# A gated delta-rule attention layer with a routed MLP on eight cores: the spread decays as one GpSimd select instead of two products

## The chip, the cores and the metric

One Trainium2 chip (trn2), all 8 cores, the same program on each. A core has TensorE (matmuls; its weight loads are shown apart), VectorE, ScalarE, GpSimd and SyncE (which issues the DMAs). The metric is the device time of the slowest core in microseconds (us).

## What is computed

The reference is one transformer layer over x of 4 x 1024 x 256: gated delta-rule attention with 32 value heads and 16 key heads, layernorm, a mixture of 8 experts with the top 2 chosen, layernorm. What the change touches is the decay g of the attention:

```python
beta = jax.nn.sigmoid(b)                              # b = x @ W_b, a = x @ W_a
g = -jnp.exp(A_log) * jax.nn.softplus(a + dt_bias)    # one number per row and value head
def step(S, inp):                                     # over the 1024 rows
    qt, kt, vt, gt, bt = inp
    S = S * jnp.exp(gt)[..., None, None]
    kv_mem = jnp.einsum('bhk,bhkv->bhv', kt, S)
    delta = (vt - kv_mem) * bt[..., None]
    S = S + kt[..., None] * delta[:, :, None, :]
    return (S, jnp.einsum('bhk,bhkv->bhv', qt, S))
```

The kernel doesn't go row by row. It takes chunks of 128 rows, and within a chunk it needs, for each pair of rows j and i, the decay between them: the exponential of the sum of the g of the rows after j up to i.

## The kernel before, in words

**Work.** Each pair of cores has one batch entry; each core computes the attention's output for 512 rows ("own" rows), and the keys and states of the 512 rows before them ("pre" rows; zeros on the first core of a pair). For each of the 16 key heads there are two groups of work, pre and own, so 32 groups g. A group has 4 chunks and 2 value heads, that is 8 units of 128x128.

**Stages.** `build_prepare` splits x into a rounded high and a low part, computes beta and g for all rows and heads and writes tables; `build_attention` runs the 32 groups; `build_moe` runs the experts. In the attention each engine follows an order written out by hand (`ORDER`, line 74): a list of named parts with which of two groups and which lag, run once a round (`run_pipeline`, line 150), one round for a head, 58.6 us of the trace. Parts A are projection, convolution and transposes; D are decays; B are key matrices and the blockwise inverse; L and F carry the state over the chunks of pre and own rows; O writes the output; W splits the next weights. Engines meet through semaphores alone; every engine issues in order.

**The decays.** For half p of a group (4 units), GpSimd writes a tile `spread` (line 500: 128 partitions, 2 parts, 4 units, 128 columns, fp32r): the upper triangle (`consts["upto"]`, 1 where column i is at or past row j) times the g of row j (`spread_decays`, line 1302, parts S_0 and S_1). Part 0 has g's high bits, part 1 the rest, so that the fast fp32r matmul loses nothing. TensorE sums it over the rows with a constant triangle as weights (`decay_sums`, line 731, parts D_0 and D_1; its matmuls are on line 739), ScalarE takes the exponential with log beta as bias (`decays`, line 981, its instructions on line 992), GpSimd zeroes the other triangle with a select over 128x1024 (`mask_decays`, line 1316, select on line 1320), VectorE multiplies it with the key products (line 1151), GpSimd sets the diagonal with another select (line 1327) and makes the first inverse (`pair_inverse`, line 1335), which TensorE transposes (line 763). There is one `spread` tile, and GpSimd may write it for the next half only when TensorE has read it: `wait(pool, decay_sum[1 - p], g + p)`, line 1306. TensorE's D_p waits for `g_spread[p]` (line 732).

**The order around it.** GpSimd, for a group: S_0, some parts of the output and of the norms (O_sum on lines 1362 to 1366, A_r on lines 1294 and 1298), products with keys (`decay_keys`, line 1351), splits of weights (line 1284), a cast into `inv_t` (line 1343), S_1, a product with keys, D_1 (the mask), B_kk (the diagonal), B_round (the first inverse), O_gate (line 1358). TensorE has D_0, then projections, an inverse level, transposes (line 712), then D_1.

**The tables.** At the end of `build_prepare`, VectorE copies g's high part, low part and log beta into `tab_b[P, 3, HK, NCHUNK, REP]`, three copies of 128x256 on line 467. The stage ends when ScalarE has also written `tab_c` (line 387).

**VectorE's convolution** (line 1116) takes its taps from PSUM, and for own rows also from `tail`, one to three columns in SBUF; the gate (line 1127) reads two SBUF tiles.

The functions that the change touches:

Of the kernel before, what the change touches and what calls it, by code (L numbers as in the profile page):

```python
# [17 lines left out]
F32 = mybir.dt.float32  # L18
# [4 lines left out]
ALU = mybir.AluOpType  # L23
ACT = mybir.ActivationFunctionType

P = 128
BATCH, SEQ, D = 4, 1024, 256
CORES = 8
HK, HV = 16, 32
REP = HV // HK  # L30
KT = D // P
NCHUNK = SEQ // P
ROWS = SEQ // 2
CH = ROWS // P
COLS = ROWS
KINDS = 2
# [3 lines left out]
HALF = UNITS // 2  # L40
# [180 lines left out]
    engine.wait_ge(sem, value)  # L221


def build_prepare(nc, x_s, w_raw, w_s, conv_w, acc, tab_b, tab_c, norm_s, consts, consts_made, d, psum):


    with ExitStack() as ctx:
# [20 lines left out]
        beta_all = sb("beta_all", [P, NCHUNK, HV], F32)  # L248
        g_hi = sb("g_hi", [P, NCHUNK, HV], F32R)
        g_lo = sb("g_lo", [P, NCHUNK, HV], F32R)  # L250
# [23 lines left out]
        def by_head(ap):  # L274
            return ap.rearrange("p c (k h) -> p c k h", h=REP)
# [141 lines left out]
        @block.vector  # L417
        def _(dve):
            v = nc.vector
            steps = 0  # L420

            def then(ins):

                nonlocal steps
                steps += 1
                ins.then_inc(dve_step, 1)
                dve.wait_ge(dve_step, steps)

            dve.wait_ge(ba_hi, 1)
            v.tensor_tensor(w_ba_s[:, 1], w_ba[:], w_ba_s[:, 0].bitcast(F32), ALU.subtract).then_inc(ba_split, 1)  # L430
            for half in range(2):
                for kt in range(KT):
                    n = half * KT + kt
                    dve.wait_ge(xT_hi, n + 1)
                    cols = slice(half * COLS, (half + 1) * COLS)
                    v.tensor_tensor(x_s[:, 1, kt, cols], psum[n][:], x_s[:, 0, kt, cols].bitcast(F32),
                                    ALU.subtract).then_inc(xT_lo, 1)
            for half in range(2):
                dve.wait_ge(ba_stored, half + 1)
                rows = ba[:, half * CH:(half + 1) * CH, :]  # L440
                v.tensor_tensor(rows, rows, ba_sums(half)[:, :, 1, :], ALU.add).then_inc(ba_added, 1)
            dve.wait_ge(ba_added, 2)
            a_part, b_part = ba[:, :, HV:], ba[:, :, 0:HV]
            v.tensor_tensor(a_part, a_part, dt_b[:].unsqueeze(1).to_broadcast([P, NCHUNK, HV]),
                            ALU.add).then_inc(biased, 1)
            dve.wait_ge(exp_done, 2)


            e = ba_abs[:]
            then(v.tensor_scalar(ln_small[:], e, -0.25, 1.0 / 3, ALU.mult, ALU.add))  # L450
            then(v.tensor_tensor(ln_small[:], ln_small[:], e, ALU.mult))
            for term in (-0.5, 1.0):
                then(v.scalar_tensor_tensor(ln_small[:], ln_small[:], term, e, ALU.add, ALU.mult))
            then(v.tensor_scalar(small[:], e, 0.02, None, ALU.is_lt))
            dve.wait_ge(ln_done, 1)
            then(v.copy_predicated(ln_big[:], small[:], ln_small[:]))

            then(v.scalar_tensor_tensor(beta_all[:], b_part, 0.0, ln_big[:, :, 0:HV], ALU.min, ALU.subtract))
            then(v.scalar_tensor_tensor(g_all[:], a_part, 0.0, ln_big[:, :, HV:], ALU.max, ALU.add))
            then(v.tensor_scalar(a_log[:], a_log[:], -1.0, None, ALU.mult))  # L460
            v.tensor_tensor(g_all[:], g_all[:], a_log[:].unsqueeze(1).to_broadcast([P, NCHUNK, HV]),
                            ALU.mult).then_inc(g_done, 1)
            dve.wait_ge(g_done, 1)
            then(v.tensor_copy(g_hi[:], g_all[:]))
            then(v.tensor_tensor(g_lo[:], g_all[:], g_hi[:].bitcast(F32), ALU.subtract))
            for q, src in enumerate((g_hi[:].bitcast(F32), g_lo[:].bitcast(F32), beta_all[:])):
                v.tensor_copy(tab_b[:, q].rearrange("p k c h -> p c k h"), by_head(src))
            dve.wait_ge(decay_exp, 2)


def build_attention(nc, x_s, w_raw, w_s, conv_w, acc, tab_b, tab_c, norm_s, consts, first, d, psum):


    with ExitStack() as ctx:
# [25 lines left out]
        spread = sb("spread", [P, 2, HALF, P], F32R)  # L500
# [46 lines left out]
        g_spread = [sem(f"g_spread{p}") for p in range(2)]  # L547
# [345 lines left out]
        def _(act):  # L893
# [87 lines left out]
            def decays(p):  # L981

                def emit(g):
                    wait(act, decay_sum[p], g + 1)

                    wait(act, kk_scaled, g)
                    wait(act, m_ready, g // KINDS)
                    wait(act, last_ready, g)
                    for i in range(HALF):
                        u = p * HALF + i  # L990
                        c = (g % KINDS) * CH + u // REP
                        last = copy(decay[:, u, :], bank_b[p][:, i * P:(i + 1) * P], ACT.Exp,
                                    bias=tab_b[:, 2, g // KINDS, c, u % REP:u % REP + 1])
                    last.then_inc(decay_ready[p], 1)
                return emit

# [281 lines left out]
        def _(pool):  # L1278
            power = consts["minus_half"]
            one, zero = pool.to_reg(1.0), pool.to_reg(0.0)  # L1280
# [21 lines left out]
            def spread_decays(p):  # L1302

                def emit(g):

                    wait(pool, decay_sum[1 - p], g + p)
                    first = (g % KINDS) * CH + p * 2
                    for i in range(2):
                        g_part = tab_b[:, i, g // KINDS, first:first + 2, :].rearrange("p c h -> p (c h)")
                        last = nc.gpsimd.tensor_tensor(  # L1310
                            spread[:, i], consts["upto"][:].unsqueeze(1).to_broadcast([P, HALF, P]),
                            g_part.unsqueeze(2).to_broadcast([P, HALF, P]), ALU.mult)
                    last.then_inc(g_spread[p], 1)
                return emit

            def mask_decays(g):
# [382 lines left out]
def build(nc, d):  # L1699
    with ExitStack() as ctx:  # L1700
        def sb(name, shape, dt):
            return ctx.enter_context(nc.sbuf_tensor(name, shape, dt))

        acc = sb("acc", [P, CH * D], F32)
        consts = {
            "ident": sb("ident", [P, P], F32),
            "ident_h": sb("ident_h", [P, P], F16),
            "upto": sb("upto", [P, P], F32),
            "after": sb("after", [P, P], F32),
            "ones": sb("ones", [P, P], F32),  # L1710
            "pair_mask": sb("pair_mask", [P, P], F32),
            "level_mask": sb("level_mask", [P, MASK_LEVELS, P // 2], F32),
            "minus_half": sb("minus_half", [P, HALF], F32),
            "eps4": sb("eps4", [P, CH], F32),
            "eps4p": sb("eps4p", [P, HALF], F32),
        }
        consts_made, stored = (ctx.enter_context(nc.semaphore(name)) for name in ("consts_made", "stored"))

        first = {"w": sb("w_raw_first", [P, 2, KT, FF], F32), "wo": sb("wo_raw_first", [P, MT, D], F32),
                 "gate": sb("w_gate", [P, KT, NEXP], F32), "gate_in": ctx.enter_context(nc.semaphore("first_gate_in")),  # L1720
                 "w_in": ctx.enter_context(nc.semaphore("first_w_in")),
                 "wo_in": ctx.enter_context(nc.semaphore("first_wo_in"))}
        psum = [ctx.enter_context(nc.psum_tensor(f"bank{i}", [P, COLS], F32)) for i in range(8)]
        with ExitStack() as rows:
            def sb_rows(name, shape, dt):
                return rows.enter_context(nc.sbuf_tensor(name, shape, dt))

            x_s = sb_rows("x_s", [P, 2, KT, SEQ], F32R)

            tab_b = sb_rows("tab_b", [P, 3, HK, NCHUNK, REP], F32)  # L1730
            tab_c = sb_rows("tab_c", [P, 2, HK, NCHUNK, REP], F32)
            norm_s = sb_rows("norm_s", [P, 1], F32)

            w_raw = sb_rows("w_raw", [P, KT, 6 * P], F32)
            w_s = sb_rows("w_s", [P, 2, KT, 6 * P], F32R)
            conv_w = sb_rows("conv_w", [P, HK, PROJ * TAPS], F32)
            build_prepare(nc, x_s, w_raw, w_s, conv_w, acc, tab_b, tab_c, norm_s, consts, consts_made, d, psum)
            build_attention(nc, x_s, w_raw, w_s, conv_w, acc, tab_b, tab_c, norm_s, consts, first, d, psum)
        build_moe(nc, acc, consts, first, stored, d, psum)


# [42 lines left out]
```

## Time and profile before

| | us |
|---|---|
| median of 3 runs | 1229.96 |
| lowest of the runs | 1229.13 |
| the profiled execution: its own time | 1228.28 |
| the profiled execution: span of the slowest core, 7 (first to last instruction) | 1226.5 |
| spans of the eight cores | 1223.1 to 1226.5 |
| TensorE matmul, weight load busy | 1105.5, 955.8 |
| VectorE, ScalarE, GpSimd busy | 928.7, 882.0, 736.2 |

PE is TensorE, PEld its weight load, DVE VectorE, ACT ScalarE, POOL GpSimd. A row of a group names the line of the kernel, the engine, the operation, the tile written and those read, the shape and the count, then the busy time in us and the mean of one in ns, then how long the engine was idle just before and for whom. In a timeline the columns are start and length in us, and in brackets the idle time before and who ended it. Matmuls are pipelined, and their ends are modelled.

### The profile page before, as it was taken

Reading aid. Unit: us, or ns where it says so; the run is one execution under the profiler, and the core shown is the slowest. Engines: PE = TensorE matmul, PEld = TensorE weight load, DVE = VectorE, ACT = ScalarE, POOL = GpSimd, SP = SyncE. Lnnn points to the kernel's source line nnn. Section 1 sums busy time; section 2 is a strip of 40 time slices with the busy share of each in tenths; the row PEclk is TensorE's granted clock in tenths of the full one; section 3 lists DMA queues with packets and bytes.
Section 4 is the critical chain, followed back from the end, with each engine's and each line's share of the span. In section 5 each row is a group of like instructions: output and inputs, shape, how many; then the busy total and the mean of one; then the engine's idle time right before and its main releaser. Section 6 shows DMA issues by size and latency. Waiting matters only on the chain. (4 is left out here: it accounts for less than half of the span.)

```text
span 1226.5 us, 29491 instructions; the slowest of 8 cores (1223.1 to 1226.5 us)
## 1 busy us (share of the span) xinstructions
PE 1105.5 (90%) x10292; PEld 955.8 (78%) x10292; DVE 928.7 (76%) x1967; ACT 882.0 (72%) x2370; POOL 736.2 (60%) x810
## 2 busy tenths in 40 slices
PE   3667799999999999999999999999999987499997
PEld 3455678888888888888888888888888776378886
DVE  3557688888888888989888888888888764434444
ACT  3367678888888888888888888888888753244431
POOL 3244556767676767666666666676767433367762
PEclk9979899999999999999999999999999998679998
DMA  2100000000000000000000000000000020313300
GB/s 67 44 9 10 13 7 15 19 20 22 20 19 19 19 19 19 19 27 20 19 19 19 19 19 18 22 17 23 17 8 19 2 70 1 103 52 104 103 1 18
DMA packets 38560, 33.07 MB, mean 27 GB/s; under 512 B 5264, under 2 KB 34192, under 8 KB 38416
## 3 DMA queue, kind: packets, MB, share of 16 engines
q1 hardware_dynamic: 37440, 31.08, 8.7%
q8 instruction: 87, 1.43, 0.5%
q14 instruction: 57, 0.47, 0.1%
q10 hardware_dynamic: 976, 0.10, 0.1%
HBM read 30.65 MB, written 0.52 MB: 25 GB/s over the span
## 5 line engine op out<-in xcount | busy, mean ns | idle before, releaser
L1116 DVE SCALAR_TENSOR_TENSOR at_conv<-bank,conv_w,at_conv 128x511 f32<-128x511 f32 x336 | 249.8, 743 | 26.7 <-ACT at_conv L921 16.5
L689 PE MATMUL bank<-x_s,w_s 128*128 128x512 f32 (+1 forms) x768 | 200.9, 396 | 11.4 <-DVE at_conv L1116 9.6
L1310 POOL TENSOR_TENSOR at_spread<-upto,tab_b 128x512 fp32r<-128x512 f32 x128 | 137.0, 1091 | 89.3 <-PE bank L739 89.3
L689 PEld LDWEIGHTS bank<-x_s,w_s 128*128 128x128 f32 x768 | 135.7, 195 | 36.7 <-DVE at_conv L1116 8.9
L1013 ACT ACTIVATE at_inv<-bank 128x512 f16<-128x512 f32 x160 | 96.5, 603 | 33.9 <-PE bank L798 31.7
L1176 DVE TENSOR_TENSOR at_x_l<-bank,level_mask 128x512 f16<-128x512 f32 x128 | 88.2, 689 | 36.2 <-PE bank L779 36.0
L820 PE MATMUL bank<-at_resid_r,at_inv_t 128*128 128x128 f32 x512 | 104.3, 290 | 4.0 <-DVE at_resid_r L1205 2.2
L1351 POOL TENSOR_TENSOR at_k_dec<-at_k_tok,at_last_decay 128x256 f32<-128x256 f32 x128 | 78.7, 620 | 41.1 <-PE bank L820 41.1
L921 ACT ACTIVATE at_conv<-bank,conv_w 128x512 f32<-128x512 f32 x112 | 76.9, 686 | 34.8 <-PE bank L689 34.3
L792 PE MATMUL bank<-at_inv_h,at_x_l 128*128 128x64 f16 x1536 | 79.4, 195 | 19.4 <-ACT at_x_l L1033 12.2
L1018 ACT ACTIVATE at_inv_h<-bank 128x512 f16<-128x512 f32 x160 | 96.4, 602 | 0.0
L792 PEld LDWEIGHTS bank<-at_inv_h,at_x_l 128*128 128x128 f16 x1536 | 59.6, 99 | 46.5 <-ACT at_x_l L1033 17.4
L1476 PE MATMUL bank<-moe_xT,moe_w_s 128*128 128x512 f32 x384 | 93.0, 403 | 2.0 <-DVE moe_h_f L1589 2.0
L820 PE MATMUL bank<-at_w_val,at_b_t 128*128 128x128 f32 x512 | 83.8, 291 | 7.2 <-ACT at_w_val L1048 7.2
L1476 PEld LDWEIGHTS bank<-moe_xT,moe_w_s 128*128 128x128 f32 x384 | 74.6, 196 | 18.2 <-DVE moe_h_f L1589 2.5
L820 PEld LDWEIGHTS bank<-at_resid_r,at_inv_t 128*128 128x128 f32 x512 | 80.0, 192 | 9.5 <-DVE at_resid_r L1205 3.2
L820 PE MATMUL bank<-at_w_val,at_k_dec 128*128 128x128 f32 x512 | 83.1, 290 | 3.3 <-DVE at_w_val L1214 3.1
L779 PE MATMUL bank<-at_inv,at_b_h 128*128 128x64 f16 x1536 | 79.2, 195 | 7.4 <-ACT at_inv L1013 4.0
L779 PEld LDWEIGHTS bank<-at_inv,at_b_h 128*128 128x128 f16 x1536 | 61.2, 99 | 30.7 <-issue 14.6
L1232 DVE SCALAR_TENSOR_TENSOR at_state<-at_state,tab_c,bank 128x128 f32<-128x128 f32 x224 | 65.8, 340 | 21.7 <-PE bank L820 21.6
L1335 POOL TENSOR_TENSOR at_inv_h<-at_b_t,pair_mask 128x1024 f16<-128x1024 f32 x32 | 80.5, 2516 | 2.7
L1127 DVE SCALAR_TENSOR_TENSOR at_silu<-at_silu,at_conv 128x512 f32<-128x512 f32 x112 | 80.2, 717 | 1.0 <-ACT at_silu L934 1.0
(187 smaller groups left out, 3019.7 us busy)
## 6 DMA issues: line engine op xcount, KB each, us to landing
w_raw<-in_w_proj SPq DMA_DIRECT2D x60, 128.0 KB, 2.5
moe_w_raw<-in_w SPq DMA_DIRECT2D x14, 512.0 KB, 5.4
at_w_o<-in_w_out SPq DMA_DIRECT2D x16, 256.0 KB, 2.7
w_raw<-in_w_proj SPq DMA_DIRECT2D x15, 256.0 KB, 3.1
moe_wo_raw<-in_wo SPq DMA_DIRECT2D x7, 512.0 KB, 7.7
w_raw_first<-in_w SPq DMA_DIRECT2D x2, 512.0 KB, 6.8
w_raw<-in_w_proj SPq DMA_DIRECT2D x1, 768.0 KB, 4.5
pre_x_pre<-in_x SPq DMA_DIRECT2D x1, 512.0 KB, 4.2
```

The source lines that it names most:

```text
L689: last = mm(a_bank(name, g)[:, 0:cols.stop - cols.start], w_s[:, a, kt, w_cols(j)], x_s[:, b, kt, cols], start=(n == 0), stop=(n == KT * 3 ...
L779: last = mm(bank_b[0][:, u * P // 2:(u + 1) * P // 2], b_h[:, u, :], even_blocks(inv[:, u, :], s), start=True, stop=True)
L792: last = mm(bank_b[2][:, u * P // 2:(u + 1) * P // 2], x_l[l][:, u, :], odd_blocks(inv_h[:, u, :], s), start=True, stop=True)
L820: last = mm(c_bank(name, on)[:, h * P:(h + 1) * P], lhs_of(on, h), rhs[:, on.kind, h, :], start=True, stop=True)
L1013: copy(even_blocks(inv[:], s), bank_b[1][:].rearrange(shaped, u=UNITS, s=s), ACT.Copy).then_inc(inv_ready[l].sem, 1)
L1018: copy(odd_blocks(new, s), bank_b[2][:].rearrange(shaped, u=UNITS, s=s), ACT.Copy).then_inc(inv_t_ready[l].sem, 1)
L1116: tap = nc.vector.scalar_tensor_tensor(rows, ahead, weight, rows, ALU.mult, ALU.add)
L1127: nc.vector.scalar_tensor_tensor(silu[:, j % 2], silu[:, j % 2], 1.0, conv[:, j % 2], ALU.add, ALU.mult).then_inc(silu_done[j], 1)
L1176: nc.vector.tensor_tensor(even_blocks(x_l[l][:], s), bank_b[0][:].rearrange("p (u k s) -> p u k s", u=UNITS, s=s), mask.to_broadcast([P, U ...
L1310: last = nc.gpsimd.tensor_tensor(spread[:, i], consts["upto"][:].unsqueeze(1).to_broadcast([P, HALF, P]), g_part.unsqueeze(2).to_broadcast ...
L1335: nc.gpsimd.tensor_tensor(inv_h[:], b_t[:, g % SLOTS], consts["pair_mask"][:].unsqueeze(1).to_broadcast([P, UNITS, P]), ALU.mult).then_inc ...
L1476: last = mm(psum[2 * (m % 2) + w][:], w_s[:, e % W_SLOTS, a, w, kt, m * P:(m + 1) * P], xT[:, x, kt, :], start=(n == 0), stop=(n == 3 * KT ...
```

## The change

The two products of 128x512 in `spread_decays` (triangle times g, once for the high and once for the low part) become one `affine_select` of 128x1024, which reads g broadcast along the columns and keeps it where the column is at or past the row, else writes 0. For that, the high and the low part of the 4 units of a half must lie side by side, so there is a new table `tab_g`, ordered by head, half, part, chunk and value head, written by four copies of 128x128; `tab_b` keeps log beta alone. The number of instructions on GpSimd falls by 64. `tab_g` and the new `tab_b` together take the room that the old `tab_b` took.

```diff
-            for q, src in enumerate((g_hi[:].bitcast(F32), g_lo[:].bitcast(F32), beta_all[:])):
-                v.tensor_copy(tab_b[:, q].rearrange("p k c h -> p c k h"), by_head(src))
+            v.tensor_copy(tab_b[:].rearrange("p k c h -> p c k h"), by_head(beta_all[:]))
+            for q, src in enumerate((g_hi[:].bitcast(F32), g_lo[:].bitcast(F32))):
+                for c in range(2):
+                    v.tensor_copy(tab_g[:, :, :, q, c, :].rearrange("p k m h -> p m k h"),
+                                  src[:, c::2, :].rearrange("p m (k h) -> p m k h", h=REP))
...
-                                    bias=tab_b[:, 2, g // KINDS, c, u % REP:u % REP + 1])
+                                    bias=tab_b[:, g // KINDS, c, u % REP:u % REP + 1])
...
                     wait(pool, decay_sum[1 - p], g + p)
-                    first = (g % KINDS) * CH + p * 2
-                    for i in range(2):
-                        g_part = tab_b[:, i, g // KINDS, first:first + 2, :].rearrange("p c h -> p (c h)")
-                        last = nc.gpsimd.tensor_tensor(
-                            spread[:, i], consts["upto"][:].unsqueeze(1).to_broadcast([P, HALF, P]),
-                            g_part.unsqueeze(2).to_broadcast([P, HALF, P]), ALU.mult)
-                    last.then_inc(g_spread[p], 1)
+                    parts_of = tab_g[:, g // KINDS, (g % KINDS) * 2 + p].rearrange("p q c h -> p (q c h)")
+                    nc.gpsimd.affine_select(out=spread[:].rearrange("p q u i -> p (q u) i"),
+                                            in_=parts_of.unsqueeze(2).to_broadcast([P, 2 * HALF, P]),
+                                            compare_op=ALU.is_ge, fill=zero, base=0,
+                                            pattern=[[0, 2 * HALF], [1, P]],
+                                            channel_multiplier=-1).then_inc(g_spread[p], 1)
...
-            tab_b = sb_rows("tab_b", [P, 3, HK, NCHUNK, REP], F32)
+            tab_g = sb_rows("tab_g", [P, HK, NCHUNK // 2, 2, 2, REP], F32)
+            tab_b = sb_rows("tab_b", [P, HK, NCHUNK, REP], F32)
```

## Rows read from the trace of the kernel before

**Rows 1.** The page: busy time, share of the span and instructions of each engine.

```profile
PE 1105.5 (90%) x10292; PEld 955.8 (78%) x10292; DVE 928.7 (76%) x1967; ACT 882.0 (72%) x2370; POOL 736.2 (60%) x810
```

**Rows 2.** Busy time by stage: stretch, its length, then each engine; clock, DMA share, GB/s.

```profile
0.00:200.00 200.00, 141.44 (x1257) 115.46 (x1258) 131.58 (x246) 122.64 (x321) 90.20 (x126) 0.94 0.09 25
200.00:900.00 700.00, 682.11 (x7063) 595.88 (x7063) 621.58 (x1339) 603.73 (x1700) 471.04 (x540) 1.00 0.07 19
```

**Rows 3.** TensorE's waits (total, times, longest): from 200 to 900, then of 0 to 200.

```profile
PE bank L792 <- ACT at_x_l L1033: 8.7, 24, 0.4
...
PE bank L701 <- DVE at_conv L1116: 2.4, 12, 0.2
...
PE bank L763 <- POOL at_inv_h L1335: 9.3, 3, 4.2
```

**Rows 4.** GpSimd's waits from 200 to 900: total, times, longest.

```profile
POOL at_spread L1310 <- PE bank L739: 61.4, 24, 4.2
...
POOL at_decay L1320 <- ACT at_decay L992: 40.9, 24, 1.9
```

**Rows 5.** The tile of the spread: who waited for it, in us and times.

```profile
  PEld bank L739: 4.6, 15
```

**Rows 6.** GpSimd's groups by line and shape: the spread, a larger product, three selects.

```profile
L1310 POOL TENSOR_TENSOR at_spread<-upto,tab_b 128x512 fp32r<-128x512 f32 x128 | 137.0, 1091 | 89.3 <-PE bank L739 89.3
L1335 POOL TENSOR_TENSOR at_inv_h<-at_b_t,pair_mask 128x1024 f16<-128x1024 f32 x32 | 80.5, 2516 | 2.7
L1327 POOL TENSOR_SCALAR_AFFINE_SELECT at_b_t<-at_b_t 128x1024 f32<-128x1024 f32 x32 | 35.9, 1120 | 9.4 <-DVE at_b_t L1151 9.4
L1320 POOL TENSOR_SCALAR_AFFINE_SELECT at_decay<-at_decay 128x1024 f32<-128x1024 f32 x32 | 35.0, 1094 | 57.3 <-ACT at_decay L992 57.3
L309 POOL TENSOR_SCALAR_AFFINE_SELECT upto<-upto 128x128 f32<-128x128 f32 x1 | 0.3, 292 | 0.0
```

**Rows 7.** Timeline of an own group: both decay sums and the S_1 between them.

```profile
758.48 0.70 PE L739 MATMUL bank<-at_spread,at_after_r 128*128 128x512 f32 x2
...
759.26 2.45 POOL L1310 TENSOR_TENSOR at_spread<-upto,tab_b 128x512 fp32r<-128x512 f32 x2 [4.14 <-PE bank L739]
...
761.09 0.63 PE L712 MATMUL bank<-ident,at_silu 128*128 128x128 f32 x4
...
761.76 0.30 PEld L739 LDWEIGHTS bank<-at_spread,at_after_r 128*128 128x128 f32 x2 [0.28 <-POOL at_spread L1310]
761.76 0.73 PE L739 MATMUL bank<-at_spread,at_after_r 128*128 128x512 f32 x2
```

**Rows 8.** Timeline of a pre group: S_1, a step of VectorE, TensorE's load.

```profile
730.42 2.04 POOL L1310 TENSOR_TENSOR at_spread<-upto,tab_b 128x512 fp32r<-128x512 f32 x2 [0.97 <-PE bank L739]
...
732.05 0.42 DVE L1116 SCALAR_TENSOR_TENSOR at_conv<-at_tail,conv_w,at_conv 128x2 f32<-128x2 f32 x1
...
732.83 0.30 PEld L739 LDWEIGHTS bank<-at_spread,at_after_r 128*128 128x128 f32 x2
```

**Rows 9.** Timeline of the ramp's third group: S_1 and the second sums.

```profile
114.56 2.35 POOL L1310 TENSOR_TENSOR at_spread<-upto,tab_b 128x512 fp32r<-128x512 f32 x2 [9.48 <-PE bank L739]
...
116.96 0.74 PE L739 MATMUL bank<-at_spread,at_after_r 128*128 128x512 f32 x2 [0.37 <-POOL at_spread L1310]
```

**Rows 10.** VectorE's convolution steps with two SBUF inputs, and their extremes (min/median/max).

```profile
L1116 DVE SCALAR_TENSOR_TENSOR at_conv<-at_tail,conv_w,at_conv 128x3 f32<-128x3 f32 x64 | 29.5, 461 | 0.0
L1116 DVE SCALAR_TENSOR_TENSOR at_conv<-at_tail,conv_w,at_conv 128x2 f32<-128x2 f32 x64 | 24.7, 386 | 0.0
L1116 DVE SCALAR_TENSOR_TENSOR at_conv<-at_tail,conv_w,at_conv 128x1 f32<-128x1 f32 x64 | 22.1, 345 | 0.0
...
L1116 DVE SCALAR_TENSOR_TENSOR at_conv<-at_tail,conv_w,at_conv x192: 204/214/1827, 57.5 to 967.4; 128x1 f32<-128x1 f32 x64, 128x2 f32<-128x2 f32 x64, 128x3 f32<-128x3 f32 x64
```

**Rows 11.** Timeline of the end of the prepare stage: last table copy, the exponentials.

```profile
32.13 0.29 DVE L467 COPY tab_b<-pre_beta_all 128x256 f32<-128x256 f32 x1
33.06 0.66 ACT L387 ACTIVATE tab_c<-bank 128x256 f32<-128x256 f32 x2 [6.06 <-PE bank L413]
```

More of the change, by code:

```diff
@@ L221, in wait, with build_prepare @@
     engine.wait_ge(sem, value)
-def build_prepare(nc, x_s, w_raw, w_s, conv_w, acc, tab_b, tab_c, norm_s, consts, consts_made, d, psum):
+def build_prepare(nc, x_s, w_raw, w_s, conv_w, acc, tab_g, tab_b, tab_c, norm_s, consts, consts_made, d, psum):
     with ExitStack() as ctx:
@@ L465, in _, with build_attention @@
             then(v.tensor_tensor(g_lo[:], g_all[:], g_hi[:].bitcast(F32), ALU.subtract))
-            for q, src in enumerate((g_hi[:].bitcast(F32), g_lo[:].bitcast(F32), beta_all[:])):
-                v.tensor_copy(tab_b[:, q].rearrange("p k c h -> p c k h"), by_head(src))
+            v.tensor_copy(tab_b[:].rearrange("p k c h -> p c k h"), by_head(beta_all[:]))
[3 more added lines that the diff above has]
+                                  src[:, c::2, :].rearrange("p m (k h) -> p m k h", h=REP))
             dve.wait_ge(decay_exp, 2)
-def build_attention(nc, x_s, w_raw, w_s, conv_w, acc, tab_b, tab_c, norm_s, consts, first, d, psum):
+def build_attention(nc, x_s, w_raw, w_s, conv_w, acc, tab_g, tab_b, tab_c, norm_s, consts, first, d, psum):
     with ExitStack() as ctx:
@@ L1736, in build @@
             conv_w = sb_rows("conv_w", [P, HK, PROJ * TAPS], F32)
-            build_prepare(nc, x_s, w_raw, w_s, conv_w, acc, tab_b, tab_c, norm_s, consts, consts_made, d, psum)
-            build_attention(nc, x_s, w_raw, w_s, conv_w, acc, tab_b, tab_c, norm_s, consts, first, d, psum)
+            build_prepare(nc, x_s, w_raw, w_s, conv_w, acc, tab_g, tab_b, tab_c, norm_s, consts, consts_made, d, psum)
+            build_attention(nc, x_s, w_raw, w_s, conv_w, acc, tab_g, tab_b, tab_c, norm_s, consts, first, d, psum)
         build_moe(nc, acc, consts, first, stored, d, psum)
```

## The prediction

> **What bounds the kernel now.** I read five views, in this order. The busy shares come first [rows 1]: TensorE 90%, GpSimd 60%. The reader is to see that the engine of the change has 40% of the span free. Then the stages [rows 2]: from 200 to 900 us TensorE is busy for 682.11 of 700 us, VectorE for 621.58, ScalarE for 603.73, GpSimd for 471.04. That stretch is bound by TensorE; in the ramp up to 200 us and from 900 us on, chains of waits decide. Third, what TensorE waits for in the bound stretch [rows 3]: ScalarE for 8.7 us in the largest wait, VectorE for 2.4 us, and GpSimd in no row. In the ramp it waits 9.3 us for GpSimd's first inverses, in three waits. Fourth, GpSimd's own waits in the bound stretch [rows 4]: it stands still 61.4 us in 24 waits ahead of a spread, until TensorE has read the one before, and 40.9 us in 24 waits ahead of the mask of the decays. Fifth, who waits for the spread [rows 5]: TensorE's weight load in front of the decay sums, 15 times, 4.6 us in all; its matmul waits once, for 0.37 us [rows 9]. These two numbers are all that the spread costs TensorE today, directly.
>
> **What the change removes and adds on GpSimd.** It takes out 128 products of 1091 ns, 137.0 us in all [rows 6]. It puts in 64 selects over 128x1024. The trace has no select from a broadcast with this output, but a select in place over the same number of elements, the mask of the decays, at 1094 ns (the diagonal's takes 1120), and one over 128x128 at 292 ns [rows 6]. From 292 to 1094 ns for 896 more elements is 0.895 ns an element, so the cost goes with size alone. The lower end that I take is 1.09 us. The upper end is the product that writes 128x1024 with an operand broadcast over the units: 2516 ns [rows 6], which would be dearer than today's pair of 2.18 us. I take 1.10 us, as it is the same operation over the same shape. Then 64 x 1.10 is 70.4 us, and GpSimd's busy time falls by 67 us, from 736.2 to 670.
>
> **What of that lies beside other work.** There are two spreads in a group of work, S_0 and S_1. Ahead of S_1 GpSimd waits for TensorE to read S_0's tile: 24 times in the bound stretch, which holds 12 heads of 58.6 us and so 24 groups [rows 4]. So what S_0 saves does not bring S_1 forward. Behind S_1 come at most a product of keys and a cast, and then the mask of the decays, for which GpSimd waits again 24 times in 24 [rows 4]. So what S_1 saves turns into a longer wait, unless TensorE was waiting for S_1 itself. What follows S_0 (the output's scaling, the inverse norms, the splits of weights) comes up to 1.1 us sooner, and nobody waits for it: neither TensorE nor VectorE names these in the bound stretch. Of 67 us, next to nothing reaches the end this way.
>
> **The one place where TensorE does wait.** In the groups of the own rows, S_1 starts at 759.26, when the matmuls of S_0 are read, and takes 2.45 us for both products where the undisturbed pair takes 2.04. TensorE's load for the second sums comes at 761.76, after 0.28 us of waiting, and the matmuls in front of it run from 761.09 for 0.63 us, to 761.72 [rows 7]. So the matmul row shows 0.04 us of idle time, not 0.28: most of the wait lies under the transposes ahead. The pair itself then takes 0.73 us where the first pair, at 758.48, takes 0.70. That is 0.07 us a head, and the select (done by 759.26 + 1.10 + 0.41, at 760.8) removes it. For 15 heads this is 1.05 us; the bounds are 0 and the whole 4.6 us [rows 5]. I take 1.05, since TensorE issues in order and can't go ahead of its transposes. In the other groups S_1 runs from 730.42 for 2.04 us, and the load at 732.83 did not wait [rows 8]: nothing to gain there, but only 0.37 us of room.
>
> **The ramp.** In the third group S_1 starts at 114.56 and takes 2.35 us; the matmul of the second sums waits 0.37 us for it [rows 9], and from these sums goes the chain (decays, mask, key matrix, diagonal, first inverse) at whose end TensorE waits up to 4.2 us [rows 3]. That chain starts 0.37 us sooner and so ends 0.37 us sooner. The other ramp groups have TensorE's own order in front. Take 0.35 us, with bounds 0 and 0.37.
>
> **Port shared with VectorE.** A step of the convolution with both inputs in SBUF (1 to 3 columns) takes 214 ns as a rule and up to 1827 [rows 10]. One from 732.05 takes 0.42 us and ends at 732.47, where GpSimd's pair of products from 730.42 ends, at 732.46 [rows 8]. These steps sum to 76.3 us, 36 us over 192 x 0.21 us [rows 10]. Spreads are 137.0 of GpSimd's 736.2 us busy, a fifth or so, thus 7 us of VectorE's stretched time, of which half goes. VectorE's steps are waited for by TensorE for 2.4 us in the bound stretch [rows 3]. I count 0, with bounds of a 2 us loss (GpSimd's later work moved onto another such step) and a 4 us gain.
> The Trainium skill, in SBUF — State Buffer, section "Who interferes with whom", says that GpSimd and a VectorE instruction with two SBUF inputs hold one port pair exclusively for a whole instruction. The trace agrees, with the step that ends 0.01 us behind the products, twice as long as its kind. By that rule a select of 1.10 us could hold VectorE 0.06 us longer than one product of 1.04, as there is no gap at half way, and it speaks against the change; but there is one such hold where there were two.
>
> **Tables.** VectorE wrote three tables with copies that start 0.2 us apart, the last at 32.13 for 0.29 us; now there are five, of which four have half the size. At the same spacing the last one ends near 32.8. ScalarE's two exponentials, for which the stage waits anyway, start at 33.06 and take 0.66 us [rows 11]. Cost 0; without that cover, 0.4 us.
>
> **The sum.** 1.05 + 0.35 + 0 + 0 = 1.4 us less. Against the profiled execution (span 1226.5, own time 1228.28) that is a span of 1225.1 and a time of 1226.9. The runs shown reach from this 1228.28 to the median of 1229.96 with 1229.13 between them; I set the 1.4 us off the middle one and predict 1227.7 us.
>
> **The rivals.**
> *Nothing arrives.* The load's wait lies wholly under the transposes, and the 0.37 us of the ramp is taken up by the next wait. For it: the matmul row shows only 0.04 us of idle time. Against it: the pair of matmuls is longer by 0.03. Time: 1229.1.
> *VectorE gives back more.* The bound stretch is 89% busy on VectorE (621.58 of 700), and the port's stalls stand in its convolution, for which TensorE waits once a head. Its price: the half of the 7 us that goes is 3.5, but a shorter hold also lets steps miss GpSimd altogether, so at most all 7; passed on whole, with my own 1.4: 1229.1 - 8.4 = 1220.7. Against it: TensorE names VectorE for 2.4 us only.
> *The select is the slower one.* Its place is S_1, between the first and the second decay sums. If it takes 2.5 us like the product over 128x1024 [rows 6], then with the same 0.41 us of disturbance it ends 0.46 us later in the own groups and 0.09 us past the load at 732.83 in the others: 16 x 0.46 + 16 x 0.1 = 9 us, all in front of TensorE. Time: 1238. It decides from 2.04 us on; below that TensorE loses nothing. Past 2.97 us (16 x (x - 2.04) + 16 x (x - 2.36) = 24.6) it would be slower by 2%. For it: no select here reads a broadcast and writes the rounded type. Against it: nothing in the cost of the selects seen but their size.
> *The change doesn't do what it says.* The two products stay as the cost because the select is carried out in two passes: 2.2 us, time as before, 1229; it is counted with "nothing arrives".
>
> **How the numbers follow.** My forecast 0.55; nothing arrives 0.27; VectorE gives back more 0.10; the slower select 0.06; 0.02 for what I don't see. The range goes from the VectorE rival's time to short of the slow select's: 1221 to 1236. About 2% (24.6 us) is what a measurement of this kernel can tell from no change. Only a select of 3 us passes that on the slow side (0.02), and nothing worked out above does on the fast side (0.01). So within 2%: 0.97.
>
> **What would show the steps.** Right: the new group at 1.1 us in 64 instructions, GpSimd's busy time near 670 us, its wait ahead of the spread unchanged or longer, its wait ahead of the mask longer by about 1 us a group; no weight load that waits for the spread; TensorE's busy time unchanged. Wrong: a select above 2 us; a weight load that still waits; a new wait of TensorE for VectorE's convolution or for an inverse; a span that moves by over 5 us either way.

## The result, and the profile after

The kernel takes 1226.85 us after the change against 1229.72 us before (medians of 24 runs of each): the ratio is 0.9978, with an interval of 0.9971 to 0.9985. So it is faster by 2.7 us (by the ratio; the interval is 1.8 to 3.6) or 2.9 us (by the medians), which is more than the runs scatter and far less than 2%. The prediction was 1227.7 us, 1.4 us less than before, within 2%: the gain is about twice what was forecast. Three of the 24 executions before and four after are slowed, with a lower granted clock on some of the cores (1249 to 1343 us); the ratios leave them out, and where there are many of them the interval is wide.

The profiled execution took 1226.48 us, with a span of 1224.4. The page, busy time of each engine, answers to [rows 1]:

```profile
span 1224.4 us, 29429 instructions; the slowest of 8 cores (1218.0 to 1224.4 us)
PE 1103.7 (90%) x10292; PEld 957.2 (78%) x10292; DVE 923.6 (75%) x1969; ACT 881.1 (72%) x2370; POOL 675.4 (55%) x746
```

GpSimd has 64 instructions less, as 128 products gave way to 64 selects, and is busy 60.8 us less. TensorE's busy time has hardly moved (1103.7 against 1105.5 us). The group of the new select after (busy time and mean ns of one, then idle time ahead of it), beside [rows 6]:

```profile
L1311 POOL TENSOR_SCALAR_AFFINE_SELECT at_spread<-tab_g 128x1024 fp32r<-128x1024 f32 x64 | 76.0, 1188 | 102.4 <-PE bank L742 102.4
```

The tile of the spread after (ns min/median/max, then who waited for it, us and times):

```profile
L1311 POOL TENSOR_SCALAR_AFFINE_SELECT at_spread<-tab_g x64: 1082/1091/1513, 48.0 to 962.5; 128x1024 fp32r<-128x1024 f32 x64
...
  POOL at_spread L1311: 102.4, 32
  ACT at_decay L995: 0.8, 1
```

The undisturbed select takes 1.09 us, as the mask does. The line of TensorE's weight load, 4.6 us in 15 waits in [rows 5], is gone, and so is the matmul's wait of 0.37 us in the ramp [rows 9].

GpSimd's waits after, from 200 to 900 us (total, times, longest), beside [rows 4]:

```profile
POOL at_spread L1311 <- PE bank L742: 72.5, 24, 5.1
...
POOL at_decay L1322 <- ACT at_decay L995: 59.7, 24, 2.8
```

They were 61.4 and 40.9. GpSimd works 44.8 us less in this stretch (471.04 in [rows 2], now 426.29), and 29.9 us of it are found again in these two waits, ahead of which it only stands still longer.

The same place as [rows 7], after: the two decay sums, the select between them, and the mask with its neighbours behind.

```profile
757.48 0.70 PE L742 MATMUL bank<-at_spread,at_after_r 128*128 128x512 f32 x2
...
758.13 0.68 DVE L1130 SCALAR_TENSOR_TENSOR at_silu<-at_silu,at_conv 128x512 f32<-128x512 f32 x1
...
758.25 1.51 POOL L1311 TENSOR_SCALAR_AFFINE_SELECT at_spread<-tab_g 128x1024 fp32r<-128x1024 f32 x1 [5.07 <-PE bank L742]
...
760.08 0.63 PE L715 MATMUL bank<-ident,at_silu 128*128 128x128 f32 x4
...
760.44 0.30 PEld L742 LDWEIGHTS bank<-at_spread,at_after_r 128*128 128x128 f32 x2
760.47 0.71 PE L742 MATMUL bank<-at_spread,at_after_r 128*128 128x512 f32 x2
...
762.49 1.10 POOL L1322 TENSOR_SCALAR_AFFINE_SELECT at_decay<-at_decay 128x1024 f32<-128x1024 f32 x1 [2.17 <-ACT at_decay L995]
...
762.80 0.80 DVE L1119 SCALAR_TENSOR_TENSOR at_conv<-at_tail,conv_w,at_conv 128x3 f32<-128x3 f32 x1
...
763.75 0.83 PE L704 MATMUL bank<-w_s,x_s 128*128 128x256 f32 x5
```

The times in this paragraph are counted from the start of the first decay sums, 758.48 before and 757.48 after. The transposes start at 2.61 before and 2.60 after: nothing moved so far. The second decay sums start at 3.28 before [rows 7] and 2.99 after. That is 0.29 us gained, where the weight load had waited 0.28.

Now read the transposes beside the sums. Before, the sums' matmul started 0.67 us behind the start of the transposes, 0.04 behind their listed end. After, it starts 0.39 us behind their start, which is 0.24 *ahead* of that end. The ends of matmuls are modelled, and a listed end does not tell when the next one could have started. The weight load's row showed 0.28 us of wait, which is what was gained; the matmul's row showed 0.04 of it.

The gain is still there at the next projection of TensorE. These are the rows of before for that place, a little later than [rows 7]:

```profile
763.81 1.10 POOL L1320 TENSOR_SCALAR_AFFINE_SELECT at_decay<-at_decay 128x1024 f32<-128x1024 f32 x1 [1.54 <-ACT at_decay L992]
763.82 1.10 DVE L1116 SCALAR_TENSOR_TENSOR at_conv<-at_tail,conv_w,at_conv 128x3 f32<-128x3 f32 x1
...
765.07 0.83 PE L701 MATMUL bank<-w_s,x_s 128*128 128x256 f32 x5 [0.20 <-DVE at_conv L1116]
```

VectorE's step over 3 columns ends where GpSimd's mask ends, in both kernels (764.92 and 764.91; 763.60 and 763.59), and TensorE's projection follows 0.15 us behind, in both. Relative to the first sums the mask starts at 5.33 before and 5.01 after, and the projection at 6.59 and 6.27: 0.32 us sooner. So there is a second limit there, the step of VectorE that ends only with GpSimd's mask (1.10 and 0.80 us long, where its kind takes 0.21 as a rule [rows 10]), but it hangs on the mask, the mask on ScalarE's decays, and these on the second sums: it moves along.

A head is thus shorter. The first decay sums of the next head start at:

```profile
815.74 0.70 PE L742 MATMUL bank<-at_spread,at_after_r 128*128 128x512 f32 x2
```

815.74 - 757.48 is 58.26 us. Before it was 817.04 - 758.48 = 58.56 (the timeline of before has `817.04 0.70 PE L739`). The median over the regular heads is 58.29 after and 58.56 before. The eight cores of a profile agree in it within 0.05 us. There are 15 such waits, and 14 to 15 x 0.28 is 3.9 to 4.2 us.

Not all of it arrives at the end. The second sums of the last group start 4.3 us sooner on the average of the eight cores (967.8 us before, 963.5 after), but this sum has two more parts beside the waits. The ramp gave something that can't be told from scatter: in all kernels run here but e_s1_x3 the first sums of the second head start between 113.4 and 114.8 us (medians of eight cores), without an order. And two heads of the changed kernel, the second and the eleventh, are each 0.35 to 0.4 us longer than they would be, by a stall of VectorE that is shown under "Which part gains"; that takes back 0.7 us.

What follows the last second sums took 256.7 us on average before and 258.1 after, so 1.4 us more. TensorE is granted less clock there after (first line) than before (second line):

```profile
900.00:1060.00 160.00, 137.31 (x1162) 117.97 (x1161) 99.72 (x238) 94.01 (x265) 68.65 (x81) 0.90 0.06 18
...
900.00:1060.00 160.00, 136.25 (x1181) 116.73 (x1177) 102.34 (x244) 96.01 (x268) 73.81 (x87) 0.93 0.07 18
```

The clock is the third figure from the end: 0.90 against 0.93; over the cores 0.89 to 0.94 against 0.93 to 0.95. From 965 to 1015 us alone it is 0.89 to 0.97 after and 0.97 to 1.00 before. The four cores of after at 0.89 or 0.90 there spent 10.2 us at the lower of the two levels, 1.2 GHz, and took 259.4 to 259.7 us behind the last sums; the others spent 3.4 us there and took 255.7 to 258.9. TensorE's work does not tell the two kernels apart there: from 964 to 1000 us, on core 0, it was busy for 31.7 us before and 31.6 after. So the lost 1.4 us goes with the clock. Whether the change lowers it, or these executions merely differ, no run settles: e_two_prod_pre_again below has heads as short as the changed kernel and holds 0.95 to 1.00 in that stretch, e_s1_pre 0.89 to 0.97.

### The profile page after: what moved, and what is told of

Same layout as the page of the kernel before. It is cut to its first block and busy times, and to the rows that moved or that the text cites. A ratio compares the mean times of both kernels' runs of the same rounds, so it can differ in the third digit from the quotient of the medians.

```text
span 1224.4 us, 29429 instructions; the slowest of 8 cores (1218.0 to 1224.4 us)
## 1 busy us (share of the span) xinstructions
PE 1103.7 (90%) x10292; PEld 957.2 (78%) x10292; DVE 923.6 (75%) x1969; ACT 881.1 (72%) x2370; POOL 675.4 (55%) x746
## 5 line engine op out<-in xcount | busy, mean ns | idle before, releaser
L1311 POOL TENSOR_SCALAR_AFFINE_SELECT at_spread<-tab_g 128x1024 fp32r<-128x1024 f32 x64 | 76.0, 1188 | 102.4 <-PE bank L742 102.4
L1478 PE MATMUL bank<-moe_xT,moe_w_s 128*128 128x512 f32 x384 | 90.4, 395 | 1.8 <-DVE moe_h_f L1591 1.8
```

The lines of the kernel that those rows point to most:

```text
L1478: last = mm(psum[2 * (m % 2) + w][:], w_s[:, e % W_SLOTS, a, w, kt, m * P:(m + 1) * P], xT[:, x, kt, :], start=(n == 0), stop=(n == 3 * KT ...
```

## The experiments

Each run is the changed kernel with one thing altered. The length of a head is worked out as above, as the median over the regular heads of one core's profile, and scatters by some 0.05 us between kernels with the same mechanism. It tells more than the ratios, of which most have an interval that reaches from a gain to a loss. All ratios are to the kernel before. "Load waits" is TensorE's weight load waiting for the spread.

| kernel | ratio and interval | head, us | load waits |
|---|---|---|---|
| before | | 58.56 | 4.6 us, 15 |
| after | 0.9978 (0.9971 to 0.9985) | 58.29 | none |
| e_tables | 0.9987 (0.9939 to 1.0034) | 58.56 | 4.6 us, 15 |
| e_s1 | 0.9989 (0.9943 to 1.0036) | 58.25 | none |
| e_s0 | 0.9985 (0.9943 to 1.0026) | 58.61 | 4.6 us, 15 |
| e_s1_own | 0.9982 (0.9951 to 1.0013) | 58.57 | 4.6 us, 15 |
| e_s1_pre | 0.9974 (0.9962 to 0.9986) | 58.24 | none |
| e_two_prod | 1.0003 (0.9993 to 1.0012) | 58.63 | none |
| e_two_prod_pre | 0.9985 (0.9930 to 1.0039) | 58.31 | none |
| e_two_prod_pre_again | 0.9977 (0.9933 to 1.0022) | 58.31 | none |
| e_two_sel | 1.0009 (0.9962 to 1.0057) | 58.64 | none |
| e_s1_x2 | 1.0029 (1.0017 to 1.0040) | 58.79 | 6.1 us, 15 |
| e_s1_x3 | none, see there | 60.58 | 33.8 us, 32 |
| e_s0_x2 | 0.9964 (0.9910 to 1.0017) | 58.28 | none |

**Which part gains.** First the tables alone: both spreads are written by two products again, from the new table.

```
-  nc.gpsimd.affine_select(out=spread..., in_=parts_of..., ...)
+  for i in range(2):
+      last = nc.gpsimd.tensor_tensor(spread[:, i], upto..., parts_of[:, i]..., ALU.mult)
```

> Both spreads are two products again, as in the kernel before, but they read the new table tab_g; so only the table's layout and the five copies are left of the change. Three theories. The wait: the gain comes from TensorE's weight load ahead of the own groups' second decay sums, 0.28 us a head; then all of it is gone here, ratio 1.000, and the load waits 15 times for 4.6 us in all again. The port: the gain comes from VectorE being held less by GpSimd; also 1.000. The tables: if the layout of the tables were part of it, 0.999 or less.

It measured a head of 58.56 and the old load waits: the tables gain nothing, and cost nothing in a regular head. Two heads are another matter. In the own groups of the second and the eleventh head VectorE's multiplication of the mask (line 1151 before, 1154 here) starts late, on all eight cores. In the eleventh head, before and e_tables (core 0 of both):

```profile
677.03 1.22 DVE L1151 TENSOR_TENSOR at_b_t<-bank,at_decay 128x1024 f32<-128x1024 f32 x1 [0.33 <-issue]
...
677.18 1.23 DVE L1154 TENSOR_TENSOR at_b_t<-bank,at_decay 128x1024 f32<-128x1024 f32 x1 [0.67 <-issue]
```

The 0.33 us stand in every own group from the third head on, the 0.67 in the eleventh head alone; in the second head it is 0.35 before and 0.71 here. TensorE's work behind it comes as much later. The changed kernel has both stalls (0.89 and 0.84 us, where its other own groups have 0.49 in the median), and so has every other variant, with another size in the second head for some; before has neither. They make some 0.7 us together, and come with the tables or with VectorE's two more instructions; the profile shows nothing that VectorE waited for in the eleventh head, and why it stalls stays open.

The select in the second spread of each group alone, and in the first alone:

```
+  if p == 1:      # e_s1; e_s0 has p == 0
+      (one select)
+  else:
+      (two products)
```

> The select only for the second half's spread (S_1), two products for the first (S_0). The wait: the whole gain stays, a head takes 58.3 us instead of 58.57, ratio 0.998, no weight load waits for the spread. The port, or any theory in which GpSimd's busy time counts: S_1 has half of the 64 instructions, so half the gain, a head of 58.44 us, ratio 0.999.

> The select only for the first half's spread (S_0), two products for the second. The wait: no gain, a head of 58.57 us, ratio 1.000, the weight load waits 4.6 us in all, as before. The port: half the gain, a head of 58.44 us, ratio 0.999.

The whole gain is in the second spread: 58.25 against 58.61. What the first one saves is worth nothing, as predicted.

**Which group gains.** Of the second spreads, only those of own groups, and then only those of pre groups.

```
+  if p == 1 and g % KINDS == OWN:      # e_s1_pre has PRE
```

> The select only for the second half's spread of the own groups: 16 selects in place of 32 products, 112 - 16 = 96 products are left. The wait: the whole gain stays, a head of 58.3 us, ratio 0.998, GpSimd's busy time only some 16 us below before. The port: a quarter of the gain, a head of 58.5 us, ratio 0.9994.

The expectation missed, and with it the names in the prediction. The load still waits 4.6 us in 15, and a head takes 58.57. GpSimd's own waits in this kernel's tile of the spread (who waited, us and times):

```profile
  POOL at_spread L1321: 73.7, 16
  POOL at_spread L1313: 15.2, 16
```

L1321 are the products, L1313 the selects of the own groups. The long wait of 4 to 5 us, seen in [rows 7] as 4.14, stands ahead of products; the short one, 0.97 in [rows 8], ahead of selects. So what the prediction and [rows 7] call an own group is a pre group (the projection for z, L701, follows in it), and [rows 8] is an own group. The waits were read rightly, the groups' names the wrong way round.

> The select only for the second half's spread of the pre groups; all the others are two products. The run with the select in the own groups' second half kept the waits of the weight load, so the spread that TensorE waits for must be the pre group's. The wait: the whole gain is here, a head of 58.31 us as in the kernel after, no weight load waits for the spread, though 96 products are left. The port, or GpSimd's busy time: a quarter of the gain, a head of 58.5 us.

```profile
L1313 POOL TENSOR_SCALAR_AFFINE_SELECT at_spread<-tab_g x16: 1097/1506/1511, 52.5 to 932.6; 128x1024 fp32r<-128x1024 f32 x16
...
  POOL at_spread L1313: 73.9, 16
  POOL at_spread L1321: 15.3, 16
```

In this tile row of e_s1_pre 16 selects do all the work of the change's 64: 58.24 us a head, 1226.18 us, ratio 0.9974, level with the change. They take 1506 ns in the median, not 1091. From the second head on each starts 0.12 to 0.13 us behind VectorE's multiplication of the gate, as 758.25 beside 758.13 in the timeline of after. It costs nothing, since the load comes 0.7 us later (760.44 against an end of 759.76).

**Wait or work.** If only the wait counts, it can be removed without a select: two spread tiles, so that the second spread starts early, and the products as before.

```
-  spread = sb("spread", [P, 2, HALF, P], F32R)
+  spread = [sb(f"spread{p}", [P, 2, HALF, P], F32R) for p in range(2)]
-  wait(pool, decay_sum[1 - p], g + p)
+  wait(pool, decay_sum[p], g)
                  # and two products in place of the select
```

> All spreads are two products, but each half has a tile of its own, so that GpSimd writes the second half's without waiting until TensorE has read the first. GpSimd works as long as before (137 us of products). The wait: the weight load finds its spread written, a head of 58.31 us, ratio 0.998, as with the select. The port, or GpSimd's busy time: nothing changes for VectorE, a head of 58.57 us, ratio 1.000.

Missed: no load waits any more, and yet a head takes 58.63 and the ratio is 1.0003. The pre groups do gain their 0.29 us at the second sums (2.99 us behind the first, where it was 3.29 on the same core). It is lost in the own groups, whose second sums come 3.57 us behind the first, where it was 3.26. The timeline of e_two_prod (core 0) there:

```profile
789.61 2.09 POOL L1321 TENSOR_TENSOR at_spread<-upto,tab_g 128x512 fp32r<-128x512 f32 x2
...
789.71 1.09 DVE L1193 TENSOR_SCALAR at_resid<-at_v_tok 128x256 f32<-128x256 f32 x1
...
790.72 0.41 DVE L1217 TENSOR_TENSOR at_w_val<-at_w_val,bank 128x256 f32<-128x256 f32 x1
...
791.35 0.30 PEld L848 LDWEIGHTS bank<-at_state,at_qT 128*128 128x128 f32 x2 [0.24 <-issue]
```

and the same place of before (core 0), where the products come only when the first sums are read:

```profile
787.66 0.29 DVE L1190 TENSOR_SCALAR at_resid<-at_v_tok 128x256 f32<-128x256 f32 x1
...
787.96 0.42 DVE L1214 TENSOR_TENSOR at_w_val<-at_w_val,bank 128x256 f32<-128x256 f32 x1
...
788.57 2.04 POOL L1310 TENSOR_TENSOR at_spread<-upto,tab_b 128x512 fp32r<-128x512 f32 x2 [0.97 <-PE bank L739]
...
789.00 0.30 PEld L845 LDWEIGHTS bank<-at_state,at_qT 128*128 128x128 f32 x2
```

Beside GpSimd's early products VectorE's short operation (line 1193, the negation of the values) takes 1.09 us, not 0.29; what VectorE does next, and TensorE's product with the state behind it, come later. From the first decay sums of this group (789.83 and 787.79) to that load it is 1.52 us against 1.21: 0.31 us, the whole gain.

To test that reading, the own group's second spread alone is made to wait again.

```
   wait(pool, decay_sum[p], g)
+  if p == 1 and g % KINDS == OWN:
+      wait(pool, decay_sum[0], g + 1)
```

> All spreads are two products and each half has its own tile, but in the own groups the second half's spread still waits until TensorE has read the first, as in the kernel before; only in the pre groups does it start early. In the run with two tiles and no such wait the gain at the pre group (0.29 us) was lost again in the own group, where the early products held VectorE's negation of the values for 1.09 us instead of 0.29. The wait, with the port as what ate it there: the full gain, a head of 58.3 us, ratio 0.998, no load that waits for the spread, with GpSimd's 137 us of products all there. If the two tiles cost something in themselves (other addresses), or if the select's short time matters in itself: 1.000.

> The kernel of e_two_prod_pre once more, for a ratio with a narrower interval: products everywhere, a tile for each half, the own groups' second spread waiting as before. The wait, with the port: ratio 0.997 to 0.998, as for the select, a head of 58.3 us. If the select's short time counts beyond the wait: nearer to 1.000.

VectorE's operation is short again, as its tile row in e_two_prod_pre (core 0) shows:

```profile
L1193 DVE TENSOR_SCALAR at_resid<-at_v_tok x16: 284/286/288, 82.8 to 960.9; 128x256 f32<-128x256 f32 x16
```

A head takes 58.31 us, in both profiles. The median of the second time is 1226.46 us, with 1230.12 for before beside it; its interval includes no change, so this rests on the head. All 128 products are still there, some 58 us of GpSimd's work more than in the changed kernel (733 against 675 us busy), and a head is level with it. So it is the wait that counts, and not the work.

The same two tiles with selects, to see whether a short operation does the same harm:

> The kernel after, with a tile for each half, so that no spread waits for TensorE to read the other. The wait and the port: the load didn't wait in the kernel after and can't gain; the own group's early select falls on VectorE's negation of the values and holds it up to 1.1 us instead of 0.29, so a head of 58.6 us, ratio 0.999 to 1.000: the gain is lost. If only the length of GpSimd's work counts: as the kernel after, 58.3 us, 0.998, or better.

```profile
L1193 DVE TENSOR_SCALAR at_resid<-at_v_tok x16: 286/1131/1134, 83.9 to 967.4; 128x256 f32<-128x256 f32 x16
```

It does: that tile row (core 0) shows 1131 ns in the median, and a head takes 58.64 us. Here the change's own gain is undone by an earlier start alone.

**How much slack.** Spare selects into a tile that nobody reads, ahead of each second spread: one, then two, so that the second spread costs 2.2 and 3.3 us.

```
+  outs = [spread] if p == 0 else [spare[0], spread]      # e_s1_x3 has two spares
+  for out in outs:
+      last = nc.gpsimd.affine_select(out=out..., ...)
```

> The kernel after with one more select of the same size, into a spare tile, ahead of each select of a second half, so that the second spread takes 2.2 us. The wait: the prediction's sum for a slow select, 16 x (2.2 - 2.04), gives 2.6 us over the kernel before; from the kernel after it is 0.4 us a head more (a head of 58.7 us), the load waits again in the pre groups and in no others. The port: 32 more holds of 1.1 us, the same number as the kernel before had more than the kernel after, so the time of the kernel before, a head of 58.57 us.

> The kernel after with two more such selects ahead of each select of a second half, 3.3 us in all. The wait: the prediction's sum is 16 x (3.3 - 2.04) + 16 x (3.3 - 2.36) = 35 us over the kernel before, thus about 1264 us and 2.9% slower, a head of 60.8 us, and TensorE's load waits in both kinds of groups. The port, with some 0.1 us of price for a hold: under 5 us slower.

With one the kernel takes 1233.48 us, 3.6 us more than before, where the prediction's formula gives 16 x (2.2 - 2.04) = 2.6. Of the 0.23 us that a head is longer, the load's own wait makes 0.10 (6.1 against 4.6 us in 15); where the rest arises was not tried. With two, a head is 2.02 us longer than before. It ran four times (1261.45, 1262.75, 1352.29 and 1364.54 us), and no ratio was formed; the two lowest stand some 32 us above the kernel before, where the formula gives 35. All 32 groups wait by then (tile of the spread, e_s1_x3):

```profile
  PEld bank L743: 33.8, 32
```

And one spare select ahead of each *first* spread:

> The kernel after with one more select, into a spare tile, ahead of each first half's spread: 32 more holds of 1.1 us, at a place where GpSimd has slack ahead of the second half's wait. The wait: nothing, a head of 58.3 us, ratio 0.998. The port as a price for each hold wherever it stands: half or more of the gain is lost, a head of 58.45 us.

A head takes 58.28 us, as in the changed kernel: 35 us more of GpSimd's work, in the place with slack, cost a head nothing.

## Why the prediction came out right, and where it was off

- *The select costs as much as the mask, 1.10 us.* Right: 1091 ns in the median. The sum was 76.0 us and not 70.4, and GpSimd's busy time 675.4, not 670, because the selects of the pre groups are held 0.4 us by VectorE. The prediction had 0.41 of it in its end of 760.8, but not in its busy time.
- *What the first spread saves, and most of the second, becomes waiting.* Right: [rows 4] grew by 11.1 and 18.8 us; a head of e_s0 is level with before; e_two_prod_pre gets the shorter head without any of the work saved; e_s0_x2 adds 35 us of work and leaves the head as it is.
- *The one place is TensorE's load ahead of the second sums, 0.07 us a head.* The place was right, the size was not, and this is the step that failed. It chose the matmul row's 0.04 idle and 0.03 of length, and argued that "most of the wait lies under the transposes ahead". The sums came 0.29 us sooner, and a head was 0.28 shorter: the load row's 0.28 was the price, thus 3.9 to 4.2 us and not 1.05, near the upper bound of 4.6 that the prediction had from [rows 5]. Two things that the prediction did not have took part of it back: 0.7 us in the two stalls of VectorE, and 1.4 us behind the last group, where the clock was lower. So the measured gain is only twice the forecast, though the term was a quarter of its true size: losses that were not in the sum covered a part of the miss. That is luck.
- *The names of the groups* were exchanged, as e_s1_own showed. The sum was untouched, since it used the number of waits and not the name.
- *The ramp, 0.35 us.* The matmul's wait of 0.37 is gone. The last of the three waits for the first inverses, before and after:

```profile
125.49 1.03 PE L763 MATMUL bank<-ident_h,at_inv_h 128*128 128x128 f16 x8 [4.18 <-POOL at_inv_h L1335]
...
126.55 1.03 PE L766 MATMUL bank<-ident_h,at_inv_h 128*128 128x128 f16 x8 [3.14 <-POOL at_inv_h L1337]
```

  From the first decay sums of that group (113.78 and 115.30) it is 11.71 us before and 11.25 after, so 0.46 sooner, on one core of each. How much of that is left at the end of the ramp was not tried by itself.
- *The port, 0.* Right for this change, for which VectorE's busy time fell by 5.1 us and nothing of it shows in a head beyond what e_two_prod_pre has with the products kept. But it was priced by a share of stretched time; e_two_prod and e_two_sel show that what counts is the operation on which GpSimd's work falls: 0.8 us of hold on one short operation of the own group cost 0.3 us a head.
- *The tables, 0.* Right for the stage that writes them: the last copy ends at 33.37 us in the timeline of after, ahead of ScalarE's exponentials at 33.89. Not right for the attention: e_tables has the two stalls of 0.35 us, which the prediction put at nothing.
- *Rivals.* Nothing arrives: refuted, by the ratio's interval and by e_s1_pre. VectorE gives back more: its 7 us didn't come. The select is slower: refuted, though its formula came near when tried, 1 us short for 2.2 us and 3 us over for 3.3. Its 2.36 should by [rows 8] have been 2.04 + 0.37 = 2.41, which gives 34 us and not 35 for 3.3. Two passes: refuted by 1091 ns.

Open: what lowers the clock behind the last group, and why VectorE stalls in the second and the eleventh head.

## What to carry to other kernels

- To price a wait of TensorE for an operand, look at the weight load's row too, and see what starts when once the operand is early; here that row's 0.28 us was the gain, and the matmul's row, idle only from a modelled end, had 0.04.
- Work saved on an engine with slack is worth what the bound engine waits for it, at that place, and not the sum of busy time: 16 of 64 selects were the whole gain, and a second tile with the old products gave a head as short.
- When work of GpSimd is moved to an earlier point, look at which operation of VectorE stands there and who waits for that one: the same 0.28 us can be lost again.
- The median of the regular heads hides what happens in single ones: compare every head with its like, also for an edit that should be neutral.

## What the runs showed of the hardware that was not expected

VectorE's negation of a 128x256 tile, with a single input in SBUF, went from 286 to 1131 ns beside GpSimd's select and to 1.09 us beside its products (e_two_sel, e_two_prod), so steps with two SBUF inputs are not the only ones that are held. The Trainium skill, in SBUF — State Buffer, section "Who interferes with whom", says that a copy, a cast or a `tensor_scalar` of VectorE can enter a mode that takes the port pair which it shares with GpSimd, and then blocks or is blocked for a whole instruction; by that rule, these rows agree.

The select was not slower for reading a broadcast and writing the rounded type: 1091 ns in the median of 64 against a mean of 1094 for the one in place [rows 6].
